# Token sums for the layer norms taken where the tokens are last written, and expert gathers issued ten ahead into places of their own

## The chip, the cores and the metric

The kernel runs on one core of a Trainium2 chip. The metric is the device time of one execution in microseconds (us). Before the change three runs took 3258.41, 3263.59 and 3266.37 us, median 3263.59. The engines are named as the profile names them: PE (TensorE matmul), PEld (its weight loads), DVE (VectorE), ACT (ScalarE), POOL (GpSimd) and SP (SyncE, which issues most DMAs here).

## The reference

A batch of 16 x 256 tokens of 128 features passes through eight layers. Each adds a block's output to the tokens, and each block works on a layer norm of them without gain or bias:

```
x = x + recurrent_cell(norm(x))        # a
x = x + quantised_ffn(norm(x))         # f
x = x + cluster_attention_and_mlp(norm(x))   # b
x = x + quantised_ffn(norm(x))         # f
x = x + strided_attention(norm(x))     # c
x = x + experts(norm(x))               # m
x = x + causal_attention(norm(x))      # d
x = x + experts(norm(x))               # m
```

Here `norm(x) = (x - mean) / sqrt(var + 1e-5)` over the features. Some blocks norm their input once more with a gain, a bias and a second epsilon. The experts' block scores the tokens against 48 experts; each expert takes the 128 tokens with its best scores, runs a small network on them, and the weighted results are added into the token rows.

## The kernel before

**Stages.** The tokens stay in SBUF as `x_resident`, 128 partitions x 32 tiles x 128 features in f32. `program` (L2545) runs the stages named by `STAGES = "afbfcmdm"` one after another; each is a block in which every engine has a program of its own, with a barrier at its end. In the profile they are cell1p, cell1s and cell1o (prepare, scan, output), ffn2, cluster3 and mlp3 (both of layer b; the attention leaves its sum in a second buffer `xa`), ffn4, rows5, moe6r and moe6e (router, experts), load, causal7, moe8r and moe8e. Tile names leave the number out.

**The norm.** `Norm` (L67) has a buffer `bn` for the sums of each token. `Norm.dve` (L88) begins with a loop on DVE: eight trips of four `bn_stats` over one tile each (L93). Each trip ends with a wait for its own last instruction. Then come eight small operations on 128 x 32 values (L98 to L105) that make mean and variance; ACT takes a square root (L86), DVE the reciprocal (L107), and where there is a second epsilon another round follows (L109 to L115). The result is a mean and a factor per token, with which each stage makes its own `xn` by `tensor_scalar`. Nine stages start in this way: cell1p, ffn2, cluster, mlp, ffn4, rows, moe6r, causal and moe8r.

**Beside it at a start.** In ffn2 and ffn4 SP loads quantised weights and POOL scales them (L187 to L190). In cluster, rows, causal and cell1p POOL clears tables (L726 to L731, L1155 to L1166, L1522 to L1531, L2031 to L2034). In cluster ACT copies two transposed weights (`wT`, L839) behind the two square roots; from these PE makes a product (L931) that DVE copies (L764) before its first `xn` (L771). In rows POOL scales and shifts the resident tokens chunk by chunk (L1174) while DVE makes `xn` (L1190). In the routers SP copies the tokens to DRAM first (L363, 2 MB), DVE makes `xn` (L412) in two buffers of four tiles, and ACT's queue writes it to DRAM (L388).

**Who writes the tokens last.** The three ffn stages do it per chunk of four tiles (`update`, L227), cluster per two tiles into `xa` (L814), rows in a loop of eight chunks at its end (L1239), causal per two tiles (L1646), cell1o per chunk (`add`, L2451), always on DVE. After an experts' stage the tokens come back from DRAM.

**The experts.** POOL's order is written out: `FETCH = 5` gathers, then for each of 48 experts `scatter(e)` and `gather(e + 5)`. A gather is an indirect DMA of 128 token rows into one of `NB = 6` places of `xg` (L518); it waits until PE has transposed the place's former content (`turn`). A scatter (L527) waits for DVE's `y` (L569, three buffers) and for the landing of the scatter before (`added`), and adds 128 rows into DRAM. Ahead of each indirect DMA stands a 1 x 1 `tensor_tensor` into `carrier` (L517, L526), which takes the waits. Weights come through SP into six places.

Of the kernel before, what the change touches and what calls it, by code (L numbers as in the profile page):

```python
# [12 lines left out]
P = 128  # L13
# [53 lines left out]
class Norm:  # L67
# [3 lines left out]
    def __init__(self, st, inner_eps=None, eps=OUTER_EPS):  # L71
        self.inner_eps, self.eps = inner_eps, eps
        self.bn = st.sb("bn", [P, NT, 6])
# [43 lines left out]

def bcast(ap, n):

    return ap.unsqueeze(2).to_broadcast([ap.shape[0], ap.shape[1], n])  # L120
# [13 lines left out]
def ffn_stage(nc, name, X, ident, a, XA=None):  # L134
# [5 lines left out]
    with nc.cleanup_on_exit(), ExitStack() as ctx:  # L140
        st = Stage(nc, ctx, name)
        norm = Norm(st, 1e-5) if quantised else Norm(st, None, 1e-6)
# [23 lines left out]
        with nc.Block() as block:  # L166
# [27 lines left out]
            def _(dve):  # L194
# [34 lines left out]

                norm.dve(nc, dve, step, source)  # L230
# [5 lines left out]
                for c in range(NC):  # L236
# [5 lines left out]
                    if c:  # L242
                        update(c - 1)
                update(NC - 1)

# [65 lines left out]
def moe_stage(nc, name, X, ident, a, dest):  # L311
# [8 lines left out]
    FETCH = 5  # L320
# [3 lines left out]
    with ExitStack() as outer:  # L324
# [7 lines left out]
        with nc.cleanup_on_exit(), ExitStack() as ctx:  # L332
            st = Stage(nc, ctx, name + "r")
            norm = Norm(st)
# [132 lines left out]
        with nc.cleanup_on_exit(), ExitStack() as ctx:  # L467
# [5 lines left out]
            carrier = st.sb("carrier", [1, 2 * E])  # L473
            xg = st.sb("xg", [P, NB, D])
# [11 lines left out]
            gathered = [st.sem(f"gathered{q}") for q in range(NB)]  # L486
# [6 lines left out]
            with nc.Block() as block:  # L493
# [17 lines left out]
                def _(pool):  # L511
                    g = nc.gpsimd

                    def gather(e):
                        if e >= NB:
                            pool.wait_ge(g_turned, e - NB + 1)
                        g.tensor_tensor(carrier[:, 2 * e:2 * e + 1], ident[0:1, 0:1], ident[0:1, 0:1], ALU.mult)  # L517
                        g.indirect_dma_start(out=xg[:, e % NB], out_offset=None, in_=xn_dram[:, :],  # L518
                                             in_offset=bass.IndirectOffsetOnAxis(ap=tok[:, e:e + 1], axis=0))\
                            .then_inc(gathered[e % NB], 16)  # L520

                    def scatter(e):
# [3 lines left out]
                        g.tensor_tensor(carrier[:, 2 * e + 1:2 * e + 2], ident[0:1, 0:1], ident[0:1, 0:1], ALU.mult)  # L526
# [56 lines left out]
                def _(pe):  # L583
                    def turn(e):
                        pe.wait_ge(gathered[e % NB], 16 * (e // NB + 1))
                        if e > 1:
                            pe.wait_ge(g_copied, e - 1)
                        nc.tensor.transpose(psX[:, e % 2, 0:P], xg[:, e % NB], ident[:]).then_inc(g_turned, 1)  # L588
# [52 lines left out]
def cluster_stage(nc, name, X, XA, ident, a):  # L641
# [15 lines left out]
    with nc.cleanup_on_exit(), ExitStack() as ctx:  # L657
# [51 lines left out]
        with nc.Block() as block:  # L709
# [47 lines left out]
            def _(dve):  # L757
# [60 lines left out]
                for tick in range(SPAN):  # L818
# [11 lines left out]
                    if x := at(tick, LOGIT_AT + 2, 4):  # L830
                        invert(x[0], x[1])
# [1773 lines left out]
```

## Time and profile before

| | |
|---|---|
| runs | 3258.41, 3263.59, 3266.37 us |
| profiled execution | 3270.2 us |
| its span | 3268.0 us |
| PE busy | 2381.4 us, 73% |
| DVE busy | 1980.5 us, 61% |
| ACT busy | 1063.3 us, 33% |
| POOL busy | 998.2 us, 31% |
| granted TensorE clock, mean | 0.832 |

The span is what the profile shows of the execution. Busy shares are means over stages of different kinds; which wait ends last is to be read stage by stage. The stages of interest begin at (us from the span's start): cell1p 11.8, cell1o 1009.8, ffn2 1044.3, cluster 1133.6, mlp 1710.9, ffn4 1794.5, rows 1881.2, moe6r 2171.3, moe6e 2330.2, causal 2571.6, moe8r 2885.4, moe8e 3040.1.

### The profile page before, as it was taken

How to read it: one execution, taken by the hardware profiler on the slowest of the kernel's cores; microseconds unless marked ns; L12 is line 12 of the kernel's file. 1: busy time of each engine (PE TensorE's matmuls, PEld its weight loads, DVE VectorE, ACT ScalarE, POOL GpSimd, SP SyncE). 2: the span in 40 equal slices, each digit the busy share in tenths (PEclk: the TensorE clock that was granted, in tenths of full speed). 3: DMA queues.
4: the chain of work that ended last, by engine and by line, in shares of the span. 5: the costliest groups of instructions: out<-in, count | busy, mean ns of one | idle time of the engine just before them, and what ended most of it. 6: DMA issues, size and time to landing. Idle time of an engine off the chain costs nothing. (4 is left out here: it accounts for less than half of the span.)

```text
span 3268.0 us, 54826 instructions
## 1 busy us (share of the span) xinstructions
PE 2381.4 (73%) x20202; PEld 1671.8 (51%) x20202; DVE 1980.5 (61%) x4546; ACT 1063.3 (33%) x1939; POOL 998.2 (31%) x1651
## 2 busy tenths in 40 slices
PE   4599999999995869999987749960256278740454
PEld 2477666766664536666655537740144155520343
DVE  4588888888886456676634565649522266559321
ACT  3222222222222325555543326730122056620222
POOL 1344444444442121111100040000266465300465
PEclk9799999999996879999988858975565579865676
DMA  1644444444441000000000000010255100010453
GB/s 56 139 91 90 92 90 92 91 91 91 90 83 41 10 1 2 2 2 2 2 9 7 8 7 4 4 53 0 67 103 99 44 4 4 4 52 0 103 106 65
DMA packets 229199, 155.29 MB, mean 48 GB/s; under 512 B 119456, under 2 KB 219088, under 8 KB 224848
## 3 DMA queue, kind: packets, MB, share of 16 engines
q1 hardware_dynamic: 203600, 135.06, 18.5%
q0 software_dynamic: 16896, 12.60, 2.9%
q10 hardware_dynamic: 8448, 4.20, 0.4%
q8 instruction: 165, 2.70, 0.3%
q14 instruction: 90, 0.74, 0.1%
HBM read 127.56 MB, written 23.21 MB: 46 GB/s over the span
## 5 line engine op out<-in xcount | busy, mean ns | idle before, releaser
L2283 POOL TENSOR_TENSOR cell1s_keep<-cell1s_S,cell1s_gate 128x256 f32<-128x256 f32 x512 | 315.3, 616 | 499.2 <-DVE cell1s_decay L2308 499.2
L2354 ACT ACTIVATE cell1s_psU<-cell1s_psP 128x256 f32<-128x256 f32 x512 | 188.4, 368 | 721.1 <-PE cell1s_psP L2377 721.1
L2377 PE MATMUL cell1s_psP<-cell_dm,cell_lhs 116*128 116x128 f32 x2048 | 364.1, 300 | 10.2 <-DMA cell_dm<-cell_v 6.9
L2377 PEld LDWEIGHTS cell1s_psP<-cell_dm,cell_lhs 116*128 116x128 f32 x2048 | 267.6, 190 | 187.7 <-DVE cell_dm L2316 165.5
L2364 PE MATMUL cell1s_psR<-cell1s_S,cell1s_lhs 128*72 128x128 f32 x2056 | 317.3, 277 | 58.8 <-DVE cell1s_S L2329 39.8
L2371 PE MATMUL cell1s_psP<-cell1s_decay,ident 128*128 128x256 f32 x1024 | 308.0, 383 | 6.6 <-DVE cell1s_decay L2308 6.6
L2364 PEld LDWEIGHTS cell1s_psR<-cell1s_S,cell1s_lhs 128*72 128x72 f32 x2056 | 231.1, 143 | 100.7 <-issue 84.3
L798 DVE TENSOR_REDUCE cluster_nmax<-cluster_psQ 128x2 f32<-128x512 f32 x256 | 165.1, 687 | 160.2 <-PE cluster_psQ L989 159.3
L2308 DVE TENSOR_TENSOR cell1s_decay<-cell1s_S,cell1s_gate 128x256 f32<-128x256 f32 x512 | 217.4, 425 | 32.8 <-DMA cell1s_gate<-cell_gate 13.2
L2329 DVE TENSOR_TENSOR cell1s_S<-cell1s_wt,cell1s_keep 128x256 f32<-128x256 f32 x512 | 214.8, 420 | 9.3 <-issue 0.2
L2322 DVE TENSOR_TENSOR cell1s_wt<-cell1s_psU,cell1s_gate 128x256 f32<-128x256 f32 x512 | 212.7, 415 | 9.9 <-ACT cell1s_psU L2354 9.3
L2316 DVE TENSOR_TENSOR cell_dm<-cell1s_psR,cell1s_mask 64x128 f32<-64x128 f32 x514 | 145.4, 283 | 115.7 <-PE cell1s_psR L2364 115.6
L748 POOL TENSOR_TENSOR cluster_slots<-cluster_ce,cluster_crec 128x512 f32<-128x512 f32 x64 | 67.1, 1048 | 391.0 <-DVE cluster_crec L792 391.0
L1630 DVE TENSOR_REDUCE causal_nmax<-causal_psQ 128x2 f32<-128x512 f32 (+1 forms) x192 | 123.6, 686 | 72.2 <-PE causal_psQ L1783 69.8
L887 ACT ACTIVATE cluster_prob<-cluster_psK 128x1024 f32<-128x1024 f32 x128 | 131.1, 1025 | 101.2 <-PE cluster_psK L1003 101.2
L2371 PEld LDWEIGHTS cell1s_psP<-cell1s_decay,ident 128*128 128x128 f32 x1024 | 153.7, 190 | 7.0 <-DVE cell1s_decay L2308 7.0
L1003 PE MATMUL cluster_psK<-cluster_strips 41*128 41x256 f32 x1024 | 148.1, 409 | 4.2 <-ACT cluster_prob L887 2.5
L989 PE MATMUL cluster_psQ<-cluster_strips 40*128 40x256 f32 x1024 | 137.4, 387 | 3.6 <-DVE cluster_nmax L798 2.1
L1213 DVE TENSOR_REDUCE rows_nmax<-rows_psQ 128x4 f32<-128x512 f32 x128 | 82.5, 687 | 82.4 <-PE rows_psQ L1361 82.4
L575 DVE TENSOR_TENSOR moe6e_pre<-moe6e_psH,moe6e_b 128x512 f32<-128x512 f32 x48 | 33.2, 692 | 163.6 <-PE moe6e_psH L596 163.6
L575 DVE TENSOR_TENSOR moe8e_pre<-moe8e_psH,moe8e_b 128x512 f32<-128x512 f32 x48 | 33.2, 692 | 163.0 <-PE moe8e_psH L596 163.0
L1003 PEld LDWEIGHTS cluster_psK<-cluster_strips 41*128 41x128 f32 x1024 | 89.7, 189 | 49.0 <-issue 34.6
(469 smaller groups left out, 4995.2 us busy)
## 6 DMA issues: line engine op xcount, KB each, us to landing
cell1s_gate<-cell_gate SPq DMA_DIRECT2D x128, 544.0 KB, 8.5
moe6e_w<-in_m_w SPq DMA_DIRECT2D x48, 256.0 KB, 2.9
moe8e_w<-in_m_w SPq DMA_DIRECT2D x48, 256.0 KB, 2.8
cell_lhs<-cell_kn SPq DMA_DIRECT2D x512, 8.0 KB
cell_dm<-cell_v SPq DMA_DIRECT2D x256, 8.0 KB
moe6e_w<-in_m_w SPq DMA_DIRECT2D x48, 64.0 KB, 3.0
moe8e_w<-in_m_w SPq DMA_DIRECT2D x48, 64.0 KB, 2.9
cell_v<-cell1p_raw SPq DMA_DIRECT2D x8, 256.0 KB, 2.5
```

The lines of the kernel that those rows point to most:

```text
L798: v.tensor_reduce(nmax[:, i % 2, :, b, n], psQ[:, b].rearrange("p (t k) -> p t k", t=2), AX, ALU.max, negate=True).then_inc(max_ready, 1)
L989: last = mm(psQ[:, r, t * 2 * P:(t + 1) * 2 * P], strips[rows, i % STRIPS, 0, n, t * P:(t + 1) * P], strips[rows, i % STRIPS, 1, n], start ...
L1003: last = mm(psK[:, r, t * 2 * P:(t + 1) * 2 * P], strips[rows, i % STRIPS, 1, n, t * P:(t + 1) * P], strips[rows, i % STRIPS, 0, n], start ...
L2283: g.tensor_tensor(half(keep, h).rearrange("p q (n i) -> p q n i", n=BL), half(S, h).rearrange("p q (n i) -> p q n i", n=BL), om.unsqueeze( ...
L2308: v.tensor_tensor(half(decay, h), half(S, h), gate[:, r, t % CH, 2 * h:2 * h + 2, 0:BL * NS], ALU.mult).then_inc(decay_ready[h], 1)
L2316: v.tensor_tensor(dm[0:2 * STRIP, k % 2, s, h], psR[h][0:2 * STRIP, 0:P], mask[:], ALU.mult)\
L2322: v.tensor_tensor(half(wt, h).rearrange("p q (n i) -> p q n i", n=BL), psU[h][:, 0:256].rearrange("p (q n i) -> p q n i", q=2, n=BL), w.un ...
L2329: v.tensor_tensor(half(S, h), half(wt, h), half(keep, h), ALU.add).then_inc(s_ready[h], 1)
L2354: nc.scalar.activation(psU[h][:, 0:256], psP[h][:, 0:256], ACT.Tanh).then_inc(u_ready[h], 1)
L2364: last = nc.tensor.matmul(psR[h][0:WIDE, 0:P], lhs1[k % 2][:, at:at + WIDE], S[:, 2 * h + x], start=x == 0, stop=x == 1)
L2371: nc.tensor.matmul(psP[h][:, 0:256], ident[:], half(decay, h).rearrange("p q f -> p (q f)"), start=True, stop=False)
L2377: last = nc.tensor.matmul(psP[h][:, x * P:(x + 1) * P], lhs2[0:DEEP, k % 2, s, h, x], dm[0:DEEP, k % 2, s, h], start=False, stop=x == 1)
```

## The change

One buffer `x_sums` replaces the nine `bn` buffers, with a flag that says whether it already holds the sums. Where it does, `Norm.dve` starts at L98. That is so in ffn2, cluster, mlp, ffn4, rows, moe6r and moe8r; cell1p and causal, whose tokens come from DRAM, still measure, with 32 `bn_stats` in a row instead of a loop. The stage that last writes the tokens measures each chunk behind its write: the ffn stages one update later, cluster and causal one tick later, rows in its last loop, cell1o behind the addition. In cluster ACT's two copies come ahead of the square roots. In the experts' stages `FETCH` is 10, every expert has a place of its own in `xg`, the gather's wait is gone, twelve semaphores count the gathers, and both `carrier` instructions are gone. The weights keep six places.

```
...
     def dve(self, nc, dve, chain, X):
         v = nc.vector
-        with dve.Fori(0, NC) as i:
-            chain.loop(i, 1)
-            for j in range(TPC):
-                last = v.bn_stats(self.bn[:, bass.ds(i * TPC + j, 1), :], X[:, bass.ds(i * TPC + j, 1), :])
-            chain(last)
-        chain.end(NC)
         bn = self.bn
+        if not self.known:
+            chain(measure(nc, bn, X, range(NT)))
...
+def measure(nc, bn, X, tiles):
+    for i in tiles:
+        last = nc.vector.bn_stats(bn[:, i:i + 1, :], X[:, i:i + 1, :])
+    return last
...
 def ffn_stage(nc, name, X, ident, a, sums, XA=None):
...
+                def summarise(c):
+                    dve.wait_ge(sum_ready, c + 1)
+                    measure(nc, norm.bn, X, range(c * TPC, (c + 1) * TPC))
...
                     if c:
                         update(c - 1)
+                    if c > 1:
+                        summarise(c - 2)
                 update(NC - 1)
+                summarise(NC - 2)
+                summarise(NC - 1)
...
 def moe_stage(nc, name, X, ident, a, sums, dest):
...
-    FETCH = 5
+    FETCH = 10
...
-            carrier = st.sb("carrier", [1, 2 * E])
-            xg = st.sb("xg", [P, NB, D])
+            xg = st.sb("xg", [P, E, D])
...
-            gathered = [st.sem(f"gathered{q}") for q in range(NB)]
+            gathered = [st.sem(f"gathered{q}") for q in range(FETCH + 2)]
...
                     def gather(e):
-                        if e >= NB:
-                            pool.wait_ge(g_turned, e - NB + 1)
-                        g.tensor_tensor(carrier[:, 2 * e:2 * e + 1], ident[0:1, 0:1], ident[0:1, 0:1], ALU.mult)
-                        g.indirect_dma_start(out=xg[:, e % NB], out_offset=None, in_=xn_dram[:, :],
+                        g.indirect_dma_start(out=xg[:, e], out_offset=None, in_=xn_dram[:, :],
                                              in_offset=bass.IndirectOffsetOnAxis(ap=tok[:, e:e + 1], axis=0))\
-                            .then_inc(gathered[e % NB], 16)
+                            .then_inc(gathered[e % (FETCH + 2)], 16)
 
                     def scatter(e):
                         pool.wait_ge(y_ready, e + 1)
                         if e:
                             pool.wait_ge(added, e * 16)
-                        g.tensor_tensor(carrier[:, 2 * e + 1:2 * e + 2], ident[0:1, 0:1], ident[0:1, 0:1], ALU.mult)
                         g.indirect_dma_start(out=dest[:, :], in_=y[:, e % 3], in_offset=None,
...
-                        pe.wait_ge(gathered[e % NB], 16 * (e // NB + 1))
+                        pe.wait_ge(gathered[e % (FETCH + 2)], 16 * (e // (FETCH + 2) + 1))
...
 def cluster_stage(nc, name, X, XA, ident, a, sums):
...
+                def summarise(i):
+                    dve.wait_ge(x_updated, i + 1)
+                    measure(nc, norm.bn, XA, range(2 * i, 2 * i + 2))
...
+                    if x := at(tick, Y_AT + 1):
+                        summarise(x[0])
+                summarise(N - 1)
...
-                norm.act(nc, act)
                 for side in range(2):
                     act.wait_ge(wT_ready, 2)
                     s.activation(wT[:, side], psA[:, side * P:(side + 1) * P], ACT.Copy).then_inc(wT_copied, 1)
+                norm.act(nc, act)
...
 def rows_stage(nc, name, X, ident, a, sums):
...
+                def summarise(c):
+                    dve.wait_ge(x_updated, c + 1)
+                    measure(nc, norm.bn, X, range(TPC * c, TPC * c + TPC))
+
                 for c in range(NC):
...
                                     ALU.add).then_inc(x_updated, 1)
+                    if c:
+                        summarise(c - 1)
+                summarise(NC - 1)
...
 def cell_output(nc, name, X, ident, a, sums, sm, sq_dram):
...
                     if c > 1:
                         add(c - 2)
+                    if c > 2:
+                        summarise(c - 3)
                 add(NC - 2)
+                summarise(NC - 3)
                 add(NC - 1)
+                summarise(NC - 2)
+                summarise(NC - 1)
...
```

`causal_stage` gets the same `summarise` as cluster, on the resident tokens, at its own `Y_AT + 1`, and a last one behind its loop.

## Rows read from the trace of the kernel before

**Rows 1.** Timeline, ffn2 (start us, us, engine, line, operation, count, idle before it)

```profile
1049.98 1.52 POOL L187 TENSOR_SCALAR ffn_w<-ffn_w1q 128x512 f32<-128x512 int32 x1 [17.59 <-DMA ffn_w2s<-in_f_fc_s]
...
1054.38 1.26 POOL L190 TENSOR_TENSOR ffn_w<-ffn_w,ffn_w2s 128x512 f32<-128x512 f32 x1
1055.30 0.98 DVE L93 BATCH_NORM_STATS2 ffn_bn<-x_resident  x4 [0.53 <-DVE ffn_bn L93]
...
1063.84 1.19 PE L279 MATMUL ffn_psA<-ffn_hT,ffn_w 128*128 128x512 f32 x1 [1.02 <-ACT ffn_hT L250]
...
1132.15 0.69 DVE L227 SCALAR_TENSOR_TENSOR x_resident<-ffn_psZ,x_resident 128x512 f32<-128x512 f32 x1 [2.81 <-PE ffn_psZ L288]
```

**Rows 2.** Timeline, the start of mlp

```profile
1711.25 0.99 DVE L93 BATCH_NORM_STATS2 mlp_bn<-xa  x4 [1.29 <-PEq L657]
...
1728.90 5.46 PE L279 MATMUL mlp_psA<-mlp_hT,mlp_w 128*128 128x512 f32 x6 [1.02 <-ACT mlp_hT L250]
```

**Rows 3.** Timeline, the start of cluster, and one tick of its loop

```profile
1137.92 6.92 POOL L727 MEMSET cluster_slots<- 128x8192 f32 x1
...
1147.18 0.18 DVE L104 TENSOR_SCALAR cluster_var<-cluster_var 128x32 f32<-128x32 f32 x1
...
1151.49 0.69 DVE L764 COPY cluster_wcl<-cluster_psQ 128x512 f32<-128x512 f32 x1 [1.72 <-PE cluster_psQ L931]
...
1153.81 0.59 DVE L771 TENSOR_SCALAR cluster_xn<-x_resident,cluster_mean,cluster_rboth 128x128 f32<-128x128 f32 x2
...
1317.63 1.29 DVE L798 TENSOR_REDUCE cluster_nmax<-cluster_psQ 128x2 f32<-128x512 f32 x2 [0.56 <-PE cluster_psQ L989]
```

**Rows 4.** Timeline, the start of rows

```profile
1891.48 0.53 POOL L1166 TENSOR_SCALAR rows_bqkv<-rows_bqkv 128x128 f32<-128x128 f32 x1
...
1897.54 2.39 DVE L1190 TENSOR_SCALAR rows_xn<-x_resident,rows_mean,rows_rboth 128x128 f32<-128x128 f32 x6
...
1898.80 1.04 POOL L1174 TENSOR_TENSOR x_resident<-x_resident,rows_grow 128x512 f32<-128x512 f32 x1 [0.77 <-DVE rows_xn L1190]
```

**Rows 5.** One line's instructions: rows' L1190 (ns min/median/max, first and last start us)

```profile
L1190 DVE TENSOR_SCALAR rows_xn<-x_resident,rows_mean,rows_rboth x32: 334/1060/1419, 1897.5 to 1923.1; 128x128 f32<-128x128 f32 x32
```

**Rows 6.** Timeline, the last update of rows

```profile
2169.74 0.69 DVE L1239 TENSOR_TENSOR x_resident<-x_resident,rows_psK 128x512 f32<-128x512 f32 x1 [0.20 <-PE rows_psK L1430]
```

**Rows 7.** Timeline, one of the chunks of cell1o

```profile
1031.94 0.69 DVE L2451 TENSOR_TENSOR x_resident<-x_resident,cell1o_psY 128x512 f32<-128x512 f32 x1 [0.61 <-PE cell1o_psY L2477]
```

**Rows 8.** Timeline, the start of cell1p

```profile
18.68 3.51 POOL L2032 MEMSET cell_dm<- 128x4096 f32 x1
...
24.26 0.18 DVE L99 TENSOR_SCALAR cell1p_mean<-cell1p_mean 128x32 f32<-128x32 f32 x1
```

**Rows 9.** Timeline, the start of causal

```profile
2584.63 0.99 DVE L93 BATCH_NORM_STATS2 causal_bn<-x_resident  x4 [0.75 <-DVE causal_bn L93]
...
2588.33 0.60 DVE L1605 TENSOR_SCALAR causal_xn<-x_resident,causal_mean,causal_rstd 128x128 f32<-128x128 f32 x2
```

**Rows 10.** Busy time by stretch, moe6r (PE, PEld, DVE, ACT, POOL, PEclk, DMA share, GB/s)

```profile
2172.00:2181.00 9.00, 0.00 (x0) 0.00 (x0) 5.79 (x24) 0.61 (x1) 1.13 (x1) 0.50 0.83 236
```

**Rows 11.** Timeline, the third chunk's xn in moe6r

```profile
2189.49 1.70 DVE L412 TENSOR_SCALAR moe6r_xn<-x_resident,moe6r_mean,moe6r_rstd 128x128 f32<-128x128 f32 x6 [1.35 <-DMA moe_xn<-moe6r_xn]
```

**Rows 12.** Timeline, POOL around one scatter of moe8e

```profile
3104.06 0.18 POOL L526 TENSOR_TENSOR moe8e_carrier<-ident 1x1 f32<-1x1 f32 x1 [0.61 <-DMA out<-moe8e_y,moe_tok]
3104.75 1.59 POOL L527 DMA_INDIRECT out<-moe8e_y,moe_tok  x1 [0.51 <-issue]
```

**Rows 13.** One line's instructions: the scatters, L527 (columns as in rows 5)

```profile
L527 POOL DMA_INDIRECT x_after<-moe6e_y,moe_tok x48: 1559/1593/1626, 2342.5 to 2551.1; - x48
L527 POOL DMA_INDIRECT out<-moe8e_y,moe_tok x48: 1552/1595/1627, 3052.8 to 3258.6; - x48
...
DMA to landing us min/median/max: 3.2/3.3/4.6
```

**Rows 14.** POOL's waits in moe8e (us in total, times, longest us)

```profile
POOL moe8e_carrier L526 <- DVE moe8e_y L569: 19.4, 18, 5.1
```

More of the change, by code:

```diff
@@ L67, with __init__ @@
 class Norm:
-    def __init__(self, st, inner_eps=None, eps=OUTER_EPS):
+    def __init__(self, st, sums, inner_eps=None, eps=OUTER_EPS):
         self.inner_eps, self.eps = inner_eps, eps
-        self.bn = st.sb("bn", [P, NT, 6])
+        self.bn, self.known = sums
         self.mean = st.sb("mean", [P, NT])
@@ L141, in ffn_stage @@
         st = Stage(nc, ctx, name)
-        norm = Norm(st, 1e-5) if quantised else Norm(st, None, 1e-6)
+        norm = Norm(st, sums, 1e-5) if quantised else Norm(st, sums, None, 1e-6)
         w1q = st.sb("w1q", [P, F], I32)
@@ L333, in moe_stage @@
             st = Stage(nc, ctx, name + "r")
-            norm = Norm(st)
+            norm = Norm(st, sums)
             xn = st.sb("xn", [P, 2, TPC, D])
@@ L658, in cluster_stage @@
         st = Stage(nc, ctx, name)
-        norm = Norm(st, 1e-6)
+        norm = Norm(st, sums, 1e-6)
         wqkv = st.sb("wqkv", [P, 3 * D])
@@ L1091, in rows_stage @@
         st = Stage(nc, ctx, name)
-        norm = Norm(st, 1e-5)
+        norm = Norm(st, sums, 1e-5)
         wqkv = st.sb("wqkv", [P, 3 * D])
@@ L1453, in causal_stage @@
         st = Stage(nc, ctx, name)
-        norm = Norm(st)
+        norm = Norm(st, sums)
         wqkv = st.sb("wqkv", [P, 3 * D])
@@ L1647, in update, with summarise @@
                                     ALU.add).then_inc(x_updated, 1)
+                def summarise(i):
+                    dve.wait_ge(x_updated, i + 1)
+                    measure(nc, norm.bn, X, range(2 * i, 2 * i + 2))
                 for T_ in range(SPAN):
@@ L1964, in cell_prepare @@
         st = Stage(nc, ctx, name + "p")
-        norm = Norm(st)
+        norm = Norm(st, sums)
         xn = st.sb("xn", [P, 2, TPC, D])
@@ L2452, in add, with summarise @@
                         .then_inc(x_updated, 1)
+                def summarise(c):
+                    dve.wait_ge(x_updated, c + 1)
+                    measure(nc, sums[0], X, range(NT)[tiles(c)])
                 for c in range(NC):
@@ L2548, in program @@
         ident = ctx.enter_context(nc.sbuf_tensor("ident", [P, P], F32))
+        bn = ctx.enter_context(nc.sbuf_tensor("x_sums", [P, NT, 6], F32))
         load_stage(nc, "load", a["x"], X, ident)
-        n = 0
+        n, known = 0, False
         for s in STAGES:
             n += 1
+            sums = bn, known
+            known = s != "m"
             if s == "f":
-                ffn_stage(nc, f"ffn{n}", X, ident, a)
+                ffn_stage(nc, f"ffn{n}", X, ident, a, sums)
             if s == "c":
-                rows_stage(nc, f"rows{n}", X, ident, a)
+                rows_stage(nc, f"rows{n}", X, ident, a, sums)
             if s == "b":
                 with nc.sbuf_tensor(f"xa{n}", [P, NT, D], F32) as XA:
-                    cluster_stage(nc, f"cluster{n}", X, XA, ident, a)
-                    ffn_stage(nc, f"mlp{n}", X, ident, a, XA)
+                    cluster_stage(nc, f"cluster{n}", X, XA, ident, a, sums)
+                    ffn_stage(nc, f"mlp{n}", X, ident, a, (bn, True), XA)
             if s == "d":
-                causal_stage(nc, f"causal{n}", X, ident, a)
+                causal_stage(nc, f"causal{n}", X, ident, a, sums)
             if s == "m":
```

29 lines of the change are left out of this document (16 added, 13 removed).

## The prediction

> **What bounds the kernel now.** The views were read in this order: the page, the timeline around each stage's start and end, the groups of single lines, POOL's waits. The page gives one core a span of 3268.0 us; with the 2.2 us around it the profiled execution took 3270.2, which is 6.6 above the median of the runs, 3263.6. No engine bounds the whole: the stages run one after another, each behind a barrier. So each edit is priced at a stage's start, at its tail, or in the experts' queue.
>
> At a start the timeline shows a loop of eight groups of four bn_stats, 0.98 us each with 0.53 us of loop between them; in ffn2 the eighth group starts at 1055.30, so the first at 1044.7, and the loop takes 11.6 us. Some ten small operations follow, and PE's first real matmul comes at 1063.84 [rows 1]. Eight other starts repeat it. In the experts' stages POOL's queue sets the pace: a scatter adds into DRAM, the next may not start until it has landed, and the median landing is 3.3 us after the issue [rows 13].
>
> **The change part by part.**
>
> *Removed: seven loops; two unrolled.* Within a group four bn_stats take 0.98, so 32 in a row without the loop are some 8 x 0.92 = 7.4 us, against 11.6: 4.2 less where the norm still measures. Where the sums are known, the whole loop goes. What is late next decides each stage:
> - ffn2: the weights land 5.3 after the stage's start, and POOL scales them from 1049.98 until 1055.64 [rows 1]. The norm and the first chunk's xn are now done by about 1050, so the first matmul waits for POOL: 1063.84 becomes about 1056.2, -7.6. ffn4 repeats it, -7.6.
> - mlp: its weights aren't scaled. The loop's 11.6 and the wait behind it fall out between 1711.25 and 1728.90 [rows 2], -11.8: the matmul comes at 1717.1. Weights that take 5.3 as in ffn2 are there by 1716.6, so they are just covered; if they come 2 later, -10.
> - cluster: here cover is lost. POOL's memsets, the long one 6.9 until 1144.84, ran beside the bn_stats [rows 3] and didn't lengthen them. Now the norm's small tensor_scalars fall under them. No row has a tensor_scalar beside a memset. The nearest is rows_xn: this tensor_scalar takes 0.334 at least, 1.06 in the median and 1.42 at most [rows 5] where POOL runs its operations of 1.04 [rows 4]; in the timeline it ends when POOL's does. Bounds: no delay (as for bn_stats), or until the memset ends. I take the second, since DVE's instruction is the same and only POOL's differs. Then L104, at 1147.18 now, runs at about 1144.9: -2.3. ACT's copies of wT now come ahead of the square roots, so DVE no longer waits 1.72 for PE before L764: -2.0 with what hangs on it. xn starts at 1149.5, not 1153.81 [rows 3]: -4.3.
> - rows: POOL is busy until 1892.01; under the same block xn starts at about 1892.4, not 1897.54 [rows 4]: -5.1.
> - cell1p, measured still: L99, now at 24.26, is held to the memset's end, 22.19 [rows 8]: -2.1 of the 4.2.
> - causal, measured still: here the groups stand 1.74 apart, eight of them 13.2, which is 5.8 more than 7.4; small POOL operations give about 0.9 back: xn at 2583.4, not 2588.33 [rows 9], -4.9.
> - moe6r, moe8r: xn could start 11.6 earlier. But a 2 MB copy of the tokens holds the DMA engines at a share of 0.83 for the first 9 us [rows 10], and the third chunk's xn waits for the first to land, until 2189.49 now [rows 11]. If the two share the engines equally it starts at about 2180.7, -8.8 (alone -11.7, behind the whole copy -6.9). Twice: -17.6.
>
> The Trainium skill, page "SBUF — State Buffer", section "Who interferes with whom", speaks against this change: a DVE tensor_scalar in its two-port mode and a GpSimd operation exclude each other, and the second to come waits for the whole of the first. By this rule, the row of rows_xn agrees (1.06 us beside 1.04 on POOL); for a memset no row here shows it, and without the rule the sum would be that of rival A.
>
> *Added: bn_stats behind the writes.* Four cost 0.98 and about 0.08 for the wait. DVE waits only for its own update; queued behind it stand the next chunk's norm and update, for which PE and the next projection wait.
> - ffn2, mlp, ffn4: in the loop DVE idles for PE, 2.81 ahead of an update [rows 1], so they cost nothing; without that idle 1.06 x 6 each. Behind the last update two sums stand on the path to the barrier, 1.95, and the next stage, its loads too, starts that much later: three times, +5.9.
> - cluster, causal: two tiles per tick, 0.52, fall into an idle stretch of about 0.56 [rows 3]; without it 16 x 0.5 = 8 each. The last one costs 0.6: +1.2 for both.
> - rows: the last updates start 0.89 apart, 0.69 of it busy and 0.20 idle [rows 6]. With a sum the step is 1.70; the last six are bound by DVE, two sums stand behind, and the stage ends at about 2176.4, not 2170.43: +6.0.
> - cell1o: each chunk has 0.61 idle [rows 7]; 1.06 doesn't fit, 0.45 x 5 = 2.2, and two sums at the end 2.0: +4.2.
>
> Sum: gains 7.6 + 7.6 + 11.8 + 4.3 + 5.1 + 2.1 + 4.9 + 17.6 = 61.0; costs 5.9 + 1.2 + 6.0 + 4.2 = 17.3; net **-43.7**.
>
> *The experts.* The scatters of the two stages start 4.44 and 4.38 us apart on average (208.6/47, 205.8/47), while the median landing, 3.3, with 0.8 behind it would give 4.1 [rows 13]: 29 us over. Most of that are slow landings, up to 4.6; the rest is y coming late, 7.3 when counted scatter by scatter. A turn that waits for its gather holds up PE's queue; ten ahead it doesn't: -7.3 (bounds 0 and -29).
>
> Carriers: after a landing come 0.18 us of carrier and 0.51 of issue [rows 12]. Without it the indirect DMA waits itself. Bounds: a gain of the whole 0.69 each; nothing, if 0.69 follows any wait; a loss too, since no row shows an indirect DMA straight behind a wait. I take 0.10, a part of the carrier's 0.18, since the carrier's row is the one that goes: 94 x 0.10 = -9.4. The gather's carrier runs inside a landing and costs nothing now; without it the gather comes nearer its scatter (rival C). Ten first gathers of 1.0 instead of five with carriers fill the 5.1 us in which POOL waited for the first y [rows 14], just; without carriers the third comes some 0.7 earlier: -1.4 for both. Net **-18.1**. That 48 places replace six moves nothing else; the weights stay six deep.
>
> In all -61.8: 3270.2 becomes 3208.4, and the median, 6.6 lower, about **3202**.
>
> **Rivals.**
> - A: a memset doesn't hold up the small operations. For it: bn_stats stayed 0.29 beside memsets; against it: rows_xn. Then cell1p gains 2 more, causal 1, cluster 4, and rows about 23, since its xn and projections run while POOL still clears: -30, so 3172.
> - B: the experts' queue stays as it is: landings set it, the issue's 0.51 and more remains, y waits for another thing, as weights. For it: most scatters start 0.8 after a landing. Then only -43.7: 3220.
> - C, slower: gathers issued straight behind the scatters compete with them, and each scatter lands as the slowest does now, 4.6 instead of 3.3. For it: that spread is there now [rows 13]; against it: the gather already runs inside each scatter's landing. 94 x 1.2 = +113, and -62: +51, so 3315. It decides from 62/94 = 0.66 us per scatter.
> - D: the sums only move: each costs behind the write what it cost at the start, and the experts give nothing: about 3260. Against it: in the three loops that wait for PE only the tails lie bare.
>
> **How the numbers follow.** Chances: forecast 0.52, A 0.25, B 0.16, C 0.05, D 0.02. The forecast's own range is 3185 to 3216: it takes the carrier's part up to 0.28 and down to a small loss, and 10 for the DMA shares and the mlp's weights. The whole range takes in A and B with some room: 3165 to 3232. What a measurement of this kernel can tell from no change is about 0.3%, 10 us; forecast, A and B lie beyond it: faster 0.93, same 0.02, slower 0.05.
>
> **What would show it.** Right: no bn_stats at the starts of seven stages; PE's first matmul in ffn2 right behind POOL's scaling, 12 us after the stage begins; L99 and L104 in cluster and rows ending as memsets end; rows' last updates 1.7 apart; scatters 4.2 apart and POOL hardly waiting for y. Wrong: small operations of 0.2 under memsets (A); an idle of 0.7 or more ahead of each scatter (B); a median landing above 4 (C). A start bound by a DMA where I have none would take away the mlp's gain or the routers'.

## The result and the profile after

The changed kernel took 3204.74 us in the median (3200.15 to 3206.28, four runs), beside 3262.22 for the kernel before on the same chip: a ratio of 0.9819, with a 95% interval of 0.9806 to 0.9833. The profiled execution has a span of 3202.4 us, 65.6 less than before. That is 8 more than the 57.5 between the medians, because the one profiled execution of the kernel before (3270.2 us) lay 8 above the median of its runs and that of the kernel after (3204.16) at the median of its own. The table below is made from these two executions and holds this difference too.

The page of the kernel after, its head and the busy times:

```profile
span 3202.4 us, 53833 instructions
...
PE 2376.6 (74%) x20202; PEld 1665.9 (52%) x20202; DVE 1995.4 (62%) x4546; ACT 1053.7 (33%) x1939; POOL 971.5 (30%) x1459
```

DVE has as many operations as before (x4546) and is even busy for longer: nothing was saved on the engine. The time came from where the sums stand. From the first instruction of each stage to that of the next, in both timelines:

| stage | before, us | after, us | change | forecast |
|---|---|---|---|---|
| cell1p | 89.9 | 86.4 | -3.5 | -2.1 |
| cell1s | 911.5 | 912.0 | +0.5 | 0 |
| cell1o | 31.5 | 33.5 | +2.0 | +4.2 |
| ffn2 | 89.0 | 83.4 | -5.5 | -5.6 |
| cluster | 577.6 | 570.6 | -7.1 | -3.7 |
| mlp | 83.6 | 71.5 | -12.1 | -9.8 |
| ffn4 | 86.4 | 79.4 | -6.9 | -5.6 |
| rows | 290.1 | 291.3 | +1.3 | +0.9 |
| moe6r | 159.0 | 149.1 | -9.9 | -8.8 |
| causal | 313.8 | 309.8 | -4.0 | -4.3 |
| moe8r | 154.8 | 149.0 | -5.7 | -8.8 |
| moe6e with load, moe8e | 469.1 | 454.6 | -14.4 | -18.1 |

The forecast column has each stage's terms together, its tail included. A single trace settles a stage only so far: in the kernels of the experiments below, moe8r takes 146.3 to 149.0 us where nothing in it differs from the kernel after, and the last row 447.5 to 458.5 in the six traces with the same experts' code.

Cluster's start after, timeline (columns as in [rows 1]); it answers to [rows 3]:

```profile
1126.99 4.36 POOL L731 MEMSET cluster_values<- 128x5120 f32 x1 [71.47 <-POOLq L142]
...
1127.28 4.11 DVE L95 TENSOR_SCALAR cluster_mean<-cluster_mean 128x32 f32<-128x32 f32 x1
1131.29 6.96 POOL L732 MEMSET cluster_slots<- 128x8192 f32 x1
...
1132.37 5.92 DVE L100 TENSOR_SCALAR cluster_var<-cluster_var 128x32 f32<-128x32 f32 x1
...
1139.49 0.19 DVE L105 TENSOR_TENSOR cluster_var<-cluster_var,cluster_rstd 128x32 f32<-128x32 f32 x1
...
1141.14 1.29 DVE L769 COPY cluster_wcl<-cluster_psQ 128x512 f32<-128x512 f32 x2
1142.34 0.59 DVE L776 TENSOR_SCALAR cluster_xn<-x_resident,cluster_mean,cluster_rboth 128x128 f32<-128x128 f32 x2
```

L95 and L100 took 0.18 each before. Now the first ends at 1131.39, 0.04 behind its memset, and the second at 1138.29, 0.04 behind the other. So the block that the forecast took over from [rows 5] holds for memsets too. In between, four operations of other forms ran at 0.19 to 0.22 beside the second memset. L769 no longer waits for PE, and xn comes 15.4 us behind the stage's start, not 20.2.

The same in cell1p, which answers to [rows 8]; ffn2's first matmul and its tail, to [rows 1]; mlp's first matmul, to [rows 2]:

```profile
18.26 3.80 DVE L95 TENSOR_SCALAR cell1p_mean<-cell1p_mean 128x32 f32<-128x32 f32 x1
...
1055.64 1.22 PE L289 MATMUL ffn_psA<-ffn_hT,ffn_w 128*128 128x512 f32 x1 [5.78 <-POOLq L133]
...
1124.60 1.64 DVE L116 BATCH_NORM_STATS2 x_sums<-x_resident 128x6 f32<-128x128 f32 x8
...
1703.35 5.16 PE L289 MATMUL mlp_psA<-mlp_hT,mlp_w 128*128 128x512 f32 x8 [1.02 <-ACT mlp_hT L260]
```

In ffn2 PE waits for POOL's scaling, as forecast, and starts 12.1 us behind the first issue of a weight load (19.5 before). In mlp it starts 5.8 behind the first DVE instruction (17.7 before). Eight bn_stats behind the last update take 1.64.

Rows' start and end, to [rows 4] and [rows 6], and moe6r's third chunk, to [rows 11]:

```profile
1857.46 0.35 DVE L105 TENSOR_TENSOR rows_var<-rows_var,rows_rstd 128x32 f32<-128x32 f32 x1
...
1859.38 27.00 DVE L1202 TENSOR_SCALAR rows_xn<-x_resident,rows_mean,rows_rboth 128x128 f32<-128x128 f32 x32
...
2135.34 0.67 DVE L1255 TENSOR_TENSOR x_resident<-x_resident,rows_psK 128x512 f32<-128x512 f32 x1
...
2136.71 0.67 DVE L1255 TENSOR_TENSOR x_resident<-x_resident,rows_psK 128x512 f32<-128x512 f32 x1
2137.30 1.65 DVE L116 BATCH_NORM_STATS2 x_sums<-x_resident 128x6 f32<-128x128 f32 x8
...
2149.82 0.35 DVE L422 TENSOR_SCALAR moe6r_xn<-x_resident,moe6r_mean,moe6r_rstd 128x128 f32<-128x128 f32 x1 [3.95 <-DMA moe_xn<-moe6r_xn]
```

The 32 xn of rows still take 27 us, each held by POOL's scaling. The updates stand 1.37 apart (0.89 before). The third chunk of xn starts 10.0 into the router (18.2 before).

The scatters, one line's instructions (columns as in [rows 5]), and POOL's timeline around one of them; they answer to [rows 13] and [rows 12]:

```profile
L532 POOL DMA_INDIRECT x_after<-moe6e_y,moe_tok x48: 1557/1586/1625, 2301.6 to 2498.4; - x48
L532 POOL DMA_INDIRECT out<-moe8e_y,moe_tok x48: 1552/1587/1623, 2991.0 to 3192.5; - x48
```

```profile
2989.74 0.94 POOL L524 DMA_INDIRECT moe8e_xg<-moe_xn,moe_tok  x1 [0.30 <-issue]
2990.99 1.62 POOL L532 DMA_INDIRECT out<-moe8e_y,moe_tok  x1 [0.30 <-issue]
...
3031.93 1.59 POOL L532 DMA_INDIRECT out<-moe8e_y,moe_tok  x1 [1.23 <-DVE moe8e_y L574]
3033.83 0.98 POOL L524 DMA_INDIRECT moe8e_xg<-moe_xn,moe_tok  x1 [0.30 <-issue]
```

The scatters are 4.19 and 4.29 us apart on average (196.8/47, 201.5/47). The first stands right behind the tenth gather, 0.30 of issue away, and not behind its y. The trace names y (L574) as the releaser of later ones, but the scatter at 3031.93 is the tenth, and its own y had been written 8.6 us earlier: what came last was the landing, which the trace no longer ties to an instruction once the indirect DMA itself waits.

### The profile page after: what moved, and what is told of

The parts are those of the page before. It is cut to its first block and busy times, and to the rows that moved or that the text cites. A ratio compares the mean times of both kernels' runs of the same rounds, so it can differ in the third digit from the quotient of the medians.

```text
span 3202.4 us, 53833 instructions
## 1 busy us (share of the span) xinstructions
PE 2376.6 (74%) x20202; PEld 1665.9 (52%) x20202; DVE 1995.4 (62%) x4546; ACT 1053.7 (33%) x1939; POOL 971.5 (30%) x1459
## 5 line engine op out<-in xcount | busy, mean ns | idle before, releaser
L1717 ACT ACTIVATE causal_prob<-causal_psK 128x1024 f32<-128x1024 f32 x96 | 98.3, 1023 | 45.4 <-PE causal_psK L1832 45.1
L1001 PEld LDWEIGHTS cluster_psQ<-cluster_strips 40*128 40x128 f32 x1024 | 99.8, 191 | 19.0 <-DVE cluster_nmax L803 3.9
```

What stands on the lines that cost most here:

```text
L1001: last = mm(psQ[:, r, t * 2 * P:(t + 1) * 2 * P], strips[rows, i % STRIPS, 0, n, t * P:(t + 1) * P], strips[rows, i % STRIPS, 1, n], start ...
```

## The experiments

All times are medians of a run's own timed executions; the ratio is to the kernel before on the same chip. "Late y" counts scatters that start under 0.5 us behind their y, the first of each stage aside; "slow" counts distances over 4.4 us between scatters that are not late. Both are of two stages together, worked out from the timelines.

| run | us | ratio (95%) | late y | slow | first scatter behind first gather, us |
|---|---|---|---|---|---|
| before | 3262.2 | 1 | 12 | 20 | 11.4, 11.9 |
| after | 3204.7 | 0.9819 (0.9806 to 0.9833) | 0 | 10 | 12.8, 12.6 |
| carriers back | 3204.9 | 0.9829 (0.9802 to 0.9856) | 0 | 9 | 13.5, 13.4 |
| five ahead | 3208.2 | 0.9829 (0.9809 to 0.9849) | 15 | 17 | 11.6, 11.7 |
| experts as before | 3216.4 | 0.9851 (0.9825 to 0.9877) | 11 | 21 | 11.5, 12.1 |
| norm without tensor_scalar | 3190.4 | 0.9777 (0.9758 to 0.9797) | 0 | 6 | 12.8, 12.6 |
| seven ahead | 3208.7 | 0.9828 (0.9798 to 0.9858) | 0 | 17 | 12.8, 11.2 |
| rows' POOL behind xn | 3190.6 | 0.9783 (0.9763 to 0.9802) | 0 | 4 | 13.3, 12.6 |
| copy behind xn | 3199.2 | 0.9795 (0.9774 to 0.9816) | 0 | 12 | 12.8, 12.6 |
| roots first | 3207.4 | one run | 0 | 10 | |
| weights at a landing | 3202.5 | 0.9814 (0.9799 to 0.9829) | 0 | 15 | |
| three together | 3167.0 | 0.9712 (0.9693 to 0.9730) | 0 | 13 | 12.8, 12.6 |
| extra 16 KB | 3215.6 | 0.9865 (0.9846 to 0.9884) | 0 | 25 | 12.8, 12.6 |
| six, then two | 3160.4 | 0.9688 (0.9668 to 0.9708) | 0 | 11 | 12.7, 11.8 |

**Carriers back.**

```
                     def gather(e):
+                        g.tensor_tensor(carrier[:, 2 * e:2 * e + 1], ident[0:1, 0:1], ident[0:1, 0:1], ALU.mult)
...
                             pool.wait_ge(added, e * 16)
+                        g.tensor_tensor(carrier[:, 2 * e + 1:2 * e + 2], ident[0:1, 0:1], ident[0:1, 0:1], ALU.mult)
```

> The kernel after, with the carrier instructions put back ahead of gather and scatter; ten gathers ahead and own places stay. Theory: the wait of 0.7 to 0.8 us behind a landing belongs to the indirect DMA and not to the carrier; only about 0.05 us per scatter (median distance of scatters 4.16 and 4.20 before, 4.11 and 4.15 after) is the carrier's, so 94 x 0.05 = about +5 us, 3209 or 3210. Rival 1, the forecast's term: +9.4 us, 3214. Rival 2: the carriers cost nothing and the change of the distance came from the gathers: 3205, median distance stays 4.11 and 4.15.

The median distance of scatters is 4.12 and 4.15 us, beside 4.11 and 4.15 without carriers. By these distances rival 2 holds: the carriers cost next to nothing at the scatters. The median time is 0.2 us off, but with runs from 3200 to 3218 the time alone could not exclude the theory's +5. The carriers do hold the first scatter back by 0.8, since they stand between ten gathers.

**Five ahead.** `FETCH = 5` instead of 10.

> The kernel after with five gathers ahead instead of ten; own places, no carriers. Theory: being far ahead is what keeps PE from waiting for a gather, so with five the y come late again and the distances over 4.4 us return (16 and 13 us over 4.1 per stage before, 5 and 9 after): about +12 us, less 2.5 for the first scatters, which no longer wait for ten gathers; 3212 to 3216. Rival: the places and the gather's removed wait did it, not the distance ahead: 3202, the first scatters of both stages about 1.2 us earlier and nothing else changed.

It lies below the expected 3212 to 3216 and above the rival's 3202; its interval overlaps that of the kernel after, so the time alone doesn't tell five ahead from ten. Late y return (15), but they cost 1.4 us over 4.1 in all; in the kernel before they cost 6.3. The larger difference lies in the landings: 17 of them are slow, 15.4 us over 4.1 in all, beside 10 and 11.3. The first scatters come 1.2 and 1.0 earlier, as expected.

**Experts as before.** The experts' code of the kernel before (`FETCH = 5`, six places, the gather's wait, carriers); the sums as after.

> The kernel after with the experts' stages as before (five ahead, six places, the gather's wait, carriers); only the sums are changed. Theory, from the stages of the two traces: the stages outside the experts are 51 us shorter, the experts' 14: 3262 - 51 = 3211. Rival, the forecast's terms: the sums are worth 44 and the experts 18: 3218.

The profiled span is 3214.6, 53.4 below that of before; the two experts' stages differ from those of before by 1.7 us together, so 51.7 are the sums'. The timed runs spread from 3204 to 3223 and their median, 3216.4, lies between theory and rival: they don't tell the two apart, the stages do.

**The norm without tensor_scalar.** The same for the two operations behind it and for the second epsilon:

```
-        chain(v.tensor_scalar(self.mean[:], self.mean[:], 0.5, None, ALU.mult))
+        chain(v.tensor_tensor(self.zero[:], self.mean[:], self.mean[:], ALU.subtract))
+        chain(v.scalar_tensor_tensor(self.mean[:], self.mean[:], 0.5, self.zero[:], ALU.mult, ALU.add))
```

> The kernel after with the tensor_scalars of the norm's small operations written as scalar_tensor_tensor with a zero tile (one more operation of 0.2 us per norm, nine norms, +2 us). Theory: a memset on POOL holds up the tensor_scalar form alone; the norm's small operations then take about 0.2 us each under memsets, and what is left is the xn operations, tensor_scalars too, which wait for the last memset: cell1p -2, cluster -3.5, rows -2, the routers -1 each, so about -9 + 2: 3197 or 3198. Rival 1: any DVE operation is held by a memset once one waits, so the scalar_tensor_tensors stretch to 4 to 6 us as well: 3205 to 3207. Rival 2: the starts are bound by POOL itself (tables and weights ready), so the small operations are short but nothing is gained: 3205 to 3207.

14 us faster than the kernel after, more than the 7 expected. Timeline of cluster's start in this kernel:

```profile
1123.51 4.36 POOL L733 MEMSET cluster_values<- 128x5120 f32 x1 [70.19 <-POOLq L144]
...
1125.20 0.19 DVE L102 SCALAR_TENSOR_TENSOR cluster_var<-cluster_var,cluster_zero 128x32 f32<-128x32 f32 x1
...
1127.81 6.92 POOL L734 MEMSET cluster_slots<- 128x8192 f32 x1
...
1131.73 0.35 DVE L105 RECIPROCAL cluster_rstd<-cluster_std 128x32 f32<-128x32 f32 x1 [6.11 <-ACT cluster_std L87]
...
1132.57 0.19 DVE L109 SCALAR_TENSOR_TENSOR cluster_normtmp<-cluster_var,cluster_zero 128x32 f32<-128x32 f32 x1
...
1133.77 1.29 DVE L771 COPY cluster_wcl<-cluster_psQ 128x512 f32<-128x512 f32 x2
...
1134.98 0.59 DVE L778 TENSOR_SCALAR cluster_xn<-x_resident,cluster_mean,cluster_rboth 128x128 f32<-128x128 f32 x2
```

L102 does what took 5.92 as a tensor_scalar, in 0.19, now under the first memset, and L109 takes 0.19 under the long one. So the form of the instruction decides, and neither the memset alone nor DVE's queue. xn, still tensor_scalars, does not wait for the memset here: the memset ends at 1134.73, while the copies of L771 run until 1135.06 and xn follows them. What DVE waits for now is ACT's first square root (6.11 us of idle time ahead of L105), which stands behind the two copies of wT. Per stage: cell1p -2.0, cluster -3.8, rows -6.2.

**Seven ahead.** `FETCH = 7`.

> The kernel after with seven gathers ahead instead of ten. Theory: two things pull against each other. Ten gathers of 1.25 us hold the first scatter of each stage back by 1.3 and 0.7 us against before; five let y come late (15 times, but only 1.5 us in all) and leave 17 landings slow (15 us over) against 10 (11 us over). Seven should keep y on time and give back the first scatters' 2 us: 3202 to 3204, first scatter 11.6 us behind the first gather, no scatter that starts 0.42 us behind its y. Rival: slow landings follow the distance itself, so that they return with seven as with five: 3206 to 3208, 16 or more distances over 4.4 us.

The rival's count holds: no y is late, and yet 17 landings are slow, as with five. The time fits it too, but its runs spread from 3197 to 3216. A turn is PE's transposition of one expert's gathered tokens: with seven ahead 43 and 44 of 48 turns start as their gather lands; with five 45 in each stage, with ten 2.

**Rows' POOL behind xn.**

```
+                pool.wait_ge(xn_ready, NC)
                 for c in range(NC):
                     tiles = slice(TPC * c, TPC * c + TPC)
-                    pool.wait_ge(xn_ready, c + 1)
```

> The kernel after with rows' scaling of the resident tokens on POOL begun only when all 32 xn are done; the first projection needs xn alone. Theory: the loop of xn takes 27 us for 32 operations of 0.27 to 0.33 because each waits for a POOL operation to end; alone they are paced by ACT's 1.21 per chunk, so the first projection comes some 12 us behind the first xn, not 29.6: rows -17, 3188, and POOL's 28 us fall beside the attention, whose DVE operations are not tensor_scalars. Rival 1: PE or ACT pace the loop anyway: no change, 3205. Rival 2: POOL's operations stretch DVE's reductions and biases in the attention by as much as they no longer stretch xn: 3200 to 3205.

Timeline of rows' start in this kernel:

```profile
1860.81 2.14 DVE L1202 TENSOR_SCALAR rows_xn<-x_resident,rows_mean,rows_rboth 128x128 f32<-128x128 f32 x8
...
1870.06 1.04 POOL L1186 TENSOR_TENSOR x_resident<-x_resident,rows_grow 128x512 f32<-128x512 f32 x1 [8.55 <-DVE rows_xn L1202]
...
1872.10 1.62 PE L1340 MATMUL rows_psA<-rows_wqkv,rows_hT 128*128 128x384 f32 x2 [1.47 <-ACT rows_hT L1268]
```

Eight xn take 2.14, and all 32 some 9 us instead of 27; the first projection comes 11.3 us behind the first xn. The stage is 20.8 shorter in the trace, the run 14 faster; the profiled execution (3173) was the fastest of four. POOL's 28 us lie beside the attention at no cost that shows.

**Copy behind xn.**

```
+                    for q in range(2):
+                        sp.wait_ge(xn_kept[q], 16 * (NC // 2))
                     sp.dma_start(dest_tiles, X[:]).then_inc(x_kept, 16)
```

> The kernel after with the routers' 2 MB copy of the tokens to DRAM issued behind the last xn copy. Theory: the first xn copy lands 4.9 us behind its issue beside that copy and took 2.2 before, so the third chunk comes 2.7 us earlier, and the later chunks are no longer slowed either: -3 to -5 in each router, 3195 to 3199; the copy itself has over 100 us of the router to land in. Rival: the eight xn copies queue on the same engines and set the pace anyhow: no change, 3203 to 3206.

The routers are 3.8 and 4.1 shorter, as expected (for moe8r, 144.9 us, the spread of 146.3 to 149.0 in kernels with the same router as after leaves 1.4 to 4.1); the median time is 5.5 lower, though the two intervals overlap. Timeline of moe6r in this kernel:

```profile
2146.32 0.39 ACTq L400 DMA_DIRECT2D moe_xn<-moe6r_xn  x1
...
2148.61 1.70 DVE L424 TENSOR_SCALAR moe6r_xn<-x_resident,moe6r_mean,moe6r_rstd 128x128 f32<-128x128 f32 x6 [1.35 <-DMA moe_xn<-moe6r_xn]
```

The third chunk follows 2.3 us behind the first copy's issue, not 4.9.

**Roots first.** One run. Cluster's `norm.act` ahead of the two copies of wT again.

> The kernel after with cluster's two copies of wT behind the square roots again. Theory (the forecast's -2.0): PE's product and DVE's copies of it come late again, cluster's first xn 2 to 3 us later than 15.4 us behind the stage's start, all else equal. Rival: the memsets hold the norm so long that the product is there anyway: first xn at the same place.

```profile
1137.92 0.69 DVE L769 COPY cluster_wcl<-cluster_psQ 128x512 f32<-128x512 f32 x1 [1.72 <-PE cluster_psQ L943]
1139.63 0.69 DVE L769 COPY cluster_wcl<-cluster_psQ 128x512 f32<-128x512 f32 x1 [1.01 <-PE cluster_psQ L943]
1140.24 0.59 DVE L776 TENSOR_SCALAR cluster_xn<-x_resident,cluster_mean,cluster_rboth 128x128 f32<-128x128 f32 x2
```

In this timeline both waits of before are back (1.72 and 1.01), and xn comes 18.1 us into the stage instead of 15.4: the order of ACT's work is worth 2.7, forecast 2.0.

**Weights at a landing.**

```
                         if e >= NB:
                             sp.wait_ge(d_ready, e - NB + 1)
+                        if e > 8:
+                            sp.wait_ge(added, 16 * (e - 8))
```

> The kernel after with one more wait on SP: the weights of expert e are asked for only when scatter e-9 has landed, some 0.75 us ahead of the next scatter, instead of 1.7 us ahead or 2.0 us behind one, where ten gathers ahead keep them. Theory: a landing turns slow when a weight load of 320 KB runs beside the scatter, and ten ahead helps by fixing the load's place between two scatters; moved to 0.7 us ahead of each scatter, slow landings come back: 20 or more distances over 4.4 us in both stages (10 in the kernel after), +8 to +30 us, 3212 to 3235. Rival: slow landings have another cause (the rows that a scatter adds to): 6 to 12 of them, 3203 to 3207.

The theory falls. The loads now stand 0.7 us ahead of every scatter, but only 15 landings are slow and the time is the same. Where they lie tells more: apart from the first two scatters of a stage, behind the scatters 7, 13, 19, 25, 33 of moe6e and 3, 9, 15, 21, 27, 35, 42 of moe8e, mostly six apart. In the DMA packets of each of these twelve stretches, and of 101 of the 120 such stretches in thirteen kernels, there is one packet that most of their neighbours lack. Here two stretches of the kernel with three edits, from 1.7 to 4.2 us behind a scatter: the first behind scatter 19 of moe6e (the next comes 5.69 later), the second behind scatter 20 (4.19). The columns are packets, MB and the share of 16 engines' time:

```profile
q0 software_dynamic: 152, 0.09, 33.8%
q1 hardware_dynamic: 425, 0.21, 29.2%
q8 instruction: 1, 0.02, 3.8%
```

```profile
q0 software_dynamic: 144, 0.07, 31.9%
q1 hardware_dynamic: 267, 0.14, 20.7%
```

The packet on q8 is a fetch of 16 KB of instructions on one DMA engine. The trace's packet records give its times: it starts 2.23 us behind scatter 19 and takes 1.51. The scatter's 128 packets of 512 bytes begin between 2.15 and 3.01 us behind scatter 20 and are over at 3.08; behind scatter 19 eight of them begin only from 3.72 to 4.07, and the fetch is over at 3.74. So eight of the 128 rows start only as the fetch ends, and the next scatter waits for them. That they share the fetch's DMA engine is read from this; the trace doesn't name the engine of a packet.

**Three together.** The edits of three runs above: the norm without tensor_scalar, rows' POOL behind xn, copy behind xn.

> The kernel after with three edits together: the norm's small operations without tensor_scalar, rows' scaling on POOL behind all xn, the routers' copy behind the xn copies. Theory: they touch different waits, except that the first two both shorten rows' start: -14, -14 to -20 and -5 to -8, of which 2 to 4 are counted twice: 3165 to 3173, faster than all the others. Rival: what one of them frees, the next bound takes (the routers' PE, rows' PE): 3180 to 3185.

3167.0: as expected, and 38 us below the kernel after. Rows is 22.6 shorter than there, so the two edits that meet there overlap by some 4.4 (6.2 + 20.8 - 22.6).

**Extra 16 KB.** On top of the weights at a landing (the buffer `junk` and a last wait for its semaphore are left out here):

```
+                        if e > 8:
+                            if e > 9:
+                                sp.wait_ge(junked, 16 * (e - 9))
+                            sp.dma_start(junk[:], a["m_w1"][0, 0].rearrange("d m -> (d m)")[0:4096].unsqueeze(0))\
+                                .then_inc(junked, 16)
```

> The kernel of the run with the weights asked for at a landing, and behind each of these weight loads one more copy of 16 KB into one partition (a buffer that nothing reads). Theory: in all traces so far a distance of scatters over 4.4 us goes with one 16 KB packet that starts 1.3 to 3.6 us behind the scatter (96 of 112; 0 of 41 where it starts at 0.5 to 1.3; 17 of 889 without one); it is the instruction fetch. If such a packet is the cause, an own one at about 2.0 us makes nearly each of the 39 scatters per stage slow, 4.9 to 5.2 instead of 4.13: +60 to +80 us, 3262 to 3283. Rival: the packet only marks the place where PE stands in its program, and something else there delays the landing; 16 KB more among 320 KB of weights change nothing: 3202 to 3208.

Neither. The run is 13 us slower than the one without these copies and the ratios' intervals don't overlap, but far from +60. The profiled execution shows why: 48 of the copies without an instruction fetch beside them took mostly 0.61 us and were over by 2.65 us behind the scatter, as its rows begin to move; there the mean distance is 4.19. In 17 cases the copy took 0.9 us or more and ended at 2.7 to 3.1; there it is 4.47 (12 of 17 over 4.4), and in all 17 the scatter's last row begins 0.31 or 0.32 us behind the copy's end. An instruction fetch takes 0.9 to 1.7. So a 16 KB packet that has nothing to do with PE's place in its program does delay a scatter when it lasts into its rows; most of the copies were too short. That profiled execution was itself the fastest of its four (3206.2), so what the others lost isn't seen in a trace.

**Six, then two.** On top of the three edits:

```
-                    for e in range(FETCH):
-                        gather(e)
+                    issued = 6
+                    for e in range(issued):
+                        gather(e)
                     for e in range(E):
                         scatter(e)
-                        if e + FETCH < E:
-                            gather(e + FETCH)
+                        for _ in range(2):
+                            if issued < min(E, e + 1 + FETCH):
+                                gather(issued)
+                                issued += 1
```

> The three edits together, and the gathers started otherwise: six ahead of the first scatter, then two behind each scatter until ten are ahead. Theory: the ten first gathers hold the first scatter of each stage back; with six it starts when its y is there, 11.4 us behind the first gather instead of 12.7, at the price of up to 1.25 us of POOL's time behind each of the next four, which lies inside a landing: -1 to -2.5 in all, 3164 to 3166. Rival: the first y is late for its gather's landing, which shares the engines with the weights, so the first scatter stays at 12.7 or the next four give it back: 3167.

The first scatter comes 0.8 earlier in moe8e and 0.1 in moe6e. 3160.4 is the fastest median of all, 6.6 below the three edits alone, but the two intervals overlap, and the two profiled executions have the same span (3165.3 and 3165.2): moe6e is 5.1 shorter, with 4 slow landings instead of 8, and other stages are longer by as much. By the first scatters the edit is worth about 1 us, and which of the two versions is faster stays open. Both are faster than before and after.

## Why the prediction was right, and where not

The time was 3205, forecast 3202: a step of 57.5 between the medians where 61.8 was forecast. By stages, in the two profiled executions, the experts gave some 4 us less than forecast and the sums some 7 more. These errors are opposite, so that the total came near is in part luck; and the 7 are no larger than the 8 by which the profiled execution of the kernel before lay above its median, so part of them may be that one execution's. The forecast took the 6.6 by which that execution lay above the first three runs to hold for the kernel after too; its profiled execution lay at the median.

**The block by memsets** was the choice that carried most: it held, and rival A (3172) fell. L95 and L100 end with their memsets, at the places that the forecast named; cluster's xn moved by 4.8 (forecast 4.3), cell1p's by 2.2 (2.1), rows' by 5.4 (5.1). The rule of the Trainium skill, page "SBUF — State Buffer", section "Who interferes with whom", agrees, also in its finer part, that an operation with two inputs in SBUF is held only by a GpSimd operation that reads SBUF: with both inputs in SBUF, L97 took 0.19 beside a memset in cluster, and L105 took 0.19 there beside nothing but 0.35 in rows beside POOL's copies.

**Starts.** The first matmul of ffn2 moved by 7.4 (forecast 7.6), of mlp by 11.8 (11.8, the weights were covered), the third chunk of the routers by 8.2 (8.8). There the prediction blamed the 2 MB copy of the tokens, and rightly: with the copy issued behind xn the routers are 3.8 and 4.1 shorter still.

**Tails** were mis-sized: eight bn_stats in a row take 1.64, not 1.95, and 32 take 6.29, not 7.4. Without the loop and with fixed addresses they start every 0.19 us, in the loop every 0.23; no run tells which of the two differences does it. Rows' step is 1.37, not 1.70, and cell1o costs 2.0, not 4.2. Cluster's remaining gain is no gain of the change: two updates near its end stand 20.4 apart instead of 23.0, where TensorE's granted clock was 0.50 before (1684 to 1688, 1.2 GHz) and 1.00 after (1672.5 to 1676.5, 2.4 GHz). In both, PE had been busy for the whole of the 4 us ahead of that; the other kernels here show 20.4 or 23.0. Together the sums are worth 51 to 52 in the profiled executions, forecast 43.7.

**Experts**: 14.4, forecast 18.1. Of two traces that is little to go by (the kernel after's experts take 447.5 to 458.5 us in six traces, those of the kernel before 469.1 and 467.4 in two), but the three terms can be told apart. Late y was right: 6.3 gone, forecast 7.3. The carriers' 9.4 was wrong; a wait of that length stays behind a landing without them (median 0.77 and 0.79 us from the landing to the next scatter, 0.81 and 0.83 with them before). That was the bound "nothing, if 0.69 follows any wait", which was rival B's part. The first scatters were wrong in sign: "fill the 5.1 us in which POOL waited for the first y" put ten gathers at 1.0 each, but they start 1.25 apart, 0.30 of it issue, so the first scatter of each stage came 1.4 and 0.7 later. What made up for it stood in no term: ten slow landings fewer, 8.6 us less over 4.1. The prediction had taken slow landings as given.

**Slow landings.** In the traces of before, after and eleven other kernels (all but the extra 16 KB), the experts' scatters that weren't late and not the first two of a stage give this, by where an instruction fetch starts behind the scatter:

| fetch starts, us behind | scatters | over 4.4 us | mean distance, us |
|---|---|---|---|
| none | 965 | 19 | 4.13 |
| 0.5 to 1.3 | 48 | 0 | 4.11 |
| 1.3 to 1.8 | 20 | 16 | 4.64 |
| 1.8 to 2.4 | 50 | 50 | 5.24 |
| 2.4 to 3.2 | 37 | 23 | 5.03 |
| 3.2 to 5 | 12 | 12 | 4.97 |

PE runs some 240 instructions between two fetches, six experts' worth (217 to 322 in the kernels before and after). With five or seven ahead PE mostly turns an expert's tokens as its gather lands, and the fetch falls at 1.3 to 2.9 us in all cases but one; with ten PE doesn't wait for a gather, and the fetch falls elsewhere, from kernel to kernel mostly at 0.7 to 1.3, near 2.3 or at 2.6 to 3.5.

That the fetch delays the landing is shown by the packets, and by the extra copies. In all 50 cases of the row "1.8 to 2.4" the last of the scatter's 128 row packets begins 0.31 us or more behind the fetch's end (0.31 or 0.32 in 48 of them), and in 43 it is exactly eight rows that begin as the fetch ends or later. In the 12 cases of the last row, though, all 128 rows had begun before the fetch: it isn't what delayed these. All six slow landings of the kernel after, other than behind the first two scatters of a stage, are like these (the fetch begins at 3.2 to 3.5 us, behind the last row). So the fetch explains most of the slow landings that are gone, and none of these six. What delays them, why the place differs between kernels with the same program on PE, and what delays the 19 scatters without a fetch, 17 of them with five or seven ahead, stays open.

## What to carry to other kernels

A measurement that stands at the start of a stage is dear because nothing runs beside it; the same instructions behind the writes cost only where the engine has no idle time, and what takes their place at the start (a memset, a weight's scaling, a copy) sets the gain, so look at that first. Small tensor_scalars on DVE beside long POOL work that only writes, as memsets do, are worth rewriting in another form, and POOL work that isn't needed yet is worth putting behind DVE's. In a chain of dependent small DMAs, look for what else uses the DMA engines at that moment, the instruction fetch too.

## What was not expected

- One instruction fetch of 16 KB, 0.9 to 1.7 us on one DMA engine, made the next scatter wait up to 1.8 us longer (50 of 50 where it began 1.8 to 2.4 us behind the scatter).
- A scalar_tensor_tensor with a zero tile does in 0.19 us under a memset what a tensor_scalar does in up to 5.9.
- Scatters whose indirect DMA waits itself follow each other hardly closer than those behind a separate 0.18 us instruction that takes the wait (4.11 and 4.15 us apart in the median, against 4.12 and 4.15).
